# Softplus by one ScalarE function, four channel blocks in one visit, in a Mamba layer

**Trace summary.** One profiled execution on the slowest core, in us unless ns is written; L12 is line 12 of the kernel. 1 busy time (PEld: TensorE's weight loads), 2 busy tenths in 40 slices (PEclk: granted clock), 3 DMA queues, 4 the chain that ended last, 5 costly groups with the idle time before them and its releaser, 6 DMA issues. The chain is left out here.

```text
span 1121.7 us, 17415 instructions; the slowest of 8 cores (1115.0 to 1121.7 us)
## 1 busy us (share of the span) xinstructions
PE 984.3 (88%) x6736; PEld 732.3 (65%) x6736; DVE 922.7 (82%) x971; ACT 674.4 (60%) x1111; POOL 832.5 (74%) x509
## 2 busy tenths in 40 slices
PE   4588989998999899999999999999899896898434
PEld 1156757766776687677767776777688685775312
DVE  3278799988998999889889988898998884667886
ACT  2675487568757965786578558856875431433314
POOL 0386699979987998799879978997899882131521
PEclk9788999999999999999999999999999998899757
DMA  5400122023201410150015002400160013410000
GB/s 140 147 5 1 30 96 94 1 59 123 85 1 40 146 43 1 40 180 9 1 40 188 1 1 59 169 11 10 40 202 11 1 48 105 137 39 1 2 0 19
DMA packets 39873, 65.11 MB, mean 58 GB/s; under 512 B 21616, under 2 KB 28528, under 8 KB 35056
## 3 DMA queue, kind: packets, MB, share of 16 engines
q1 hardware_dynamic: 39792, 64.01, 18.4%
HBM read 60.07 MB, written 3.93 MB: 57 GB/s over the span
## 5 line engine op out<-in xcount | busy, mean ns | idle before, releaser
L1030 POOL TENSOR_TENSOR m_h<-m_h,m_c_b 128x1024 f32<-128x1024 f32 x255 | 598.3, 2372 | 89.1 <-DVE m_h L1132 88.9
L1132 DVE TENSOR_TENSOR_SCAN m_h<-arena,m_bu 128x1024 f32<-128x1024 f32 x256 | 571.0, 2270 | 38.9 <-PE m_bu L498 33.2
L840 ACT ACTIVATE arena<-m_delta,m_a_neg 128x504 f32<-128x504 f32 x512 | 335.1, 710 | 49.1 <-DVE m_h L1132 49.0
L498 PE MATMUL m_bu<-arena,m_duT 64*128 64x256 f32 x2048 | 273.9, 401 | 33.6 <-DVE m_h L1132 33.3
L522 PEld LDWEIGHTS m_y<-m_ident,m_h 128*128 128x128 f32 x2048 | 232.1, 142 | 72.7 <-issue 61.7
L522 PE MATMUL m_y<-m_ident,m_h 128*128 128x128 f32 x2048 | 273.2, 277 | 0.1
L498 PEld LDWEIGHTS m_bu<-arena,m_duT 64*128 64x128 f32 x2048 | 186.9, 190 | 91.2 <-DVE m_h L1132 53.3
L1049 POOL TENSOR_TENSOR arena<-m_ident,m_bT 128x1024 f32<-128x1024 f32 x32 | 61.3, 1914 | 19.7 <-ACT m_bT L909 19.7
L576 PE MATMUL m_bank_q<-m_w_in,m_xg 128*128 128x128 f32 x512 | 63.7, 278 | 3.2 <-DVE m_sz L1181 3.2
L576 PEld LDWEIGHTS m_bank_q<-m_w_in,m_xg 128*128 128x128 f32 x512 | 60.7, 194 | 3.8 <-DVE m_sz L1181 3.5
L662 PE MATMUL m_bank_q<-m_w_out,m_sz 128*128 128x256 f32 x224 | 53.0, 379 | 0.0
(11 more groups left out here) (345 smaller groups left out, 1293.6 us busy)
## 6 DMA issues: line engine op xcount, KB each, us to landing
m_c_b<-c_scr SPq DMA_DIRECT2D x32, 1024.0 KB, 6.7
m_xg<-in_xT SPq DMA_DIRECT2D x32, 128.0 KB, 3.4
m_xtok<-in_x SPq DMA_DIRECT2D x8, 512.0 KB, 6.9
m_cg<-in_cT SPq DMA_DIRECT2D x8, 512.0 KB, 6.4
w_ternary<-m_tern_w SPq DMA_DIRECT2D x8, 256.0 KB, 3.1
t_w<-w_ternary SPq DMA_DIRECT2D x2, 1024.0 KB, 8.3
m_w_in<-in_w_in SPq DMA_DIRECT2D x2, 512.0 KB, 6.1
m_tern_w<-in_w_fc SPq DMA_DIRECT2D x4, 256.0 KB, 3.3
```

What stands on the lines that cost most here:

```text
L498: last = nc.tensor.matmul(out, duT[rows, k % 3, tau, :], diag[rows, (4 * j + nq) % DIAG_RING, tau], start=True, stop=True)
L840: nc.scalar.activation(dA[:, block_no % DA_RING, :, n, :, 1:], by_tile(delta[:, k % DELTA_RING, :])[:, :, :, 1:], ACT.Exp, scale=a_neg[:, ...
L1030: nc.gpsimd.tensor_tensor(h[:, s % H_RING], h[:, s % H_RING], c_b[:, nq].rearrange("p n (h b t) -> p h b n t", h=2, t=P)[:, half], ALU.mul ...
L1132: nc.vector.tensor_tensor_scan(h[:, s % H_RING].rearrange("p b n t -> p (b n t)"), dA[:, block_no % DA_RING, half * 2:half * 2 + 2].rearra ...
```

**Starting point.**

| what | value |
|---|---|
| time before, median of 3 runs | 1124.13 us (1123.39 to 1124.76) |
| span of the profiled execution, slowest core | 1121.7 us |
| spans of the 8 cores | 1115.0 to 1121.7 us |
| PE (TensorE) busy | 984.3 us, 88% |
| DVE (VectorE) busy | 922.7 us, 82% |
| POOL (GpSimd) busy | 832.5 us, 74% |
| ACT (ScalarE) busy | 674.4 us, 60% |
| scans on DVE | 256 of 2270 ns mean, 571.0 us |
| weighings on POOL | 255 of 2372 ns mean, 598.3 us |

**Reference program.**

```python
dt = jnp.einsum('blr,dr->bdl', dt, W_dt)
delta = jax.nn.softplus(dt + b_dt[None, :, None])
A = -jnp.exp(A_log)

def step(state, inp):
    d_t, b_t, c_t, u_t = inp
    dA = jnp.exp(d_t[..., None] * A)
    state = dA * state + (d_t * u_t)[..., None] * b_t[:, None, :]
    y_t = jnp.einsum('bdn,bn->bd', state, c_t)
    return (state, y_t)
```

**Patch.** Delta is made by one ScalarE function, Softplus, which reads a product in its PSUM bank and writes `delta`. The functions before it on ScalarE, both operations on VectorE and the addition on GpSimd are gone, with their semaphores. All four blocks stand in slot 23 on ScalarE, between two table loads (one for Softplus, one for the table of Exp and Tanh). TensorE makes the products of blocks 0 and 1 in slots 20 and 22 as before, and those of blocks 2 and 3 in slot 23, each when the block two before it has left its bank. Waits on `picked` become waits on `delta_ready`. Two buffers that the last group uses for weights get tiles of their own.

```diff
-        PE_DELTA, ACT_DELTA, ACT_LOG, DVE_DELTA, POOL_DELTA = (20, 22, 26, 28), (21, 23, 26, 29), (22, 25, 27, 30), (23, 25, 27, 31), (23, 25, 27, 31)
+        PE_DELTA, ACT_DELTA = (20, 22, 23, 23), 23
...
-                    if m in PE_DELTA:
-                        c = PE_DELTA.index(m)
+                    for c in range(CI):
+                        if m != PE_DELTA[c]:
+                            continue
...
                         if c >= 2:
 
-                            pe.wait_ge(picked, 4 * g + c - 1)
+                            pe.wait_ge(delta_ready, 4 * g + c - 1)
                         nc.tensor.matmul((bank_p, bank_r)[c % 2][:], w_dt[:, c * P:(c + 1) * P], dtr[:], start=True, stop=True).then_inc(dpre_ready, 1)
...
-                        nc.scalar.activation(ab[:, c % 2, :], bank[:], ACT.Abs, bias=b_dt[:, c:c + 1]).then_inc(abs_done, 1)
-                        nc.scalar.activation(delta[:, k % DELTA_RING, :], bank[:], ACT.Relu, bias=b_dt[:, c:c + 1]).then_inc(relu_done, 1)
-                    if m in ACT_LOG:
...
-                        nc.scalar.activation(small[:], ab[:, c % 2, :], ACT.Relu, bias=small_bias[:]).then_inc(small_done, 1)
-                        act.wait_ge(relu_done, k + 1)
-                        nc.scalar.activation(bank[:], ab[:, c % 2, :], ACT.Exp, scale=-1.0).then_inc(exp_done, 1)
-                        act.wait_ge(exp_done, k + 1)
-                        nc.scalar.activation(sq[:], bank[:], ACT.Square, scale=3.0 ** -0.5, bias=square_bias[:]).then_inc(square_done, 1)
-                        nc.scalar.activation(ab[:, c % 2, :], bank[:], ACT.Ln, bias=1.0).then_inc(log_done, 1)
...
+                    if m == ACT_DELTA:
+                        nc.scalar.preload_act_table_set("softplus")
+                        for c in range(CI):
+                            k, bank = 4 * g + c, (bank_p, bank_r)[c % 2]
+                            act.wait_ge(dpre_ready, k + 1)
+                            if k >= DELTA_RING:
+
+                                act.wait_ge(du_ready, k - DELTA_RING + 1)
+                            nc.scalar.activation(delta[:, k % DELTA_RING, :], bank[:], ACT.Softplus, bias=b_dt[:, c:c + 1]).then_inc(delta_ready, 1)
+                        nc.scalar.preload_act_table_set("exp_and_others")
...
-                                nc.gpsimd.tensor_tensor(delta[:, k % DELTA_RING, :], delta[:, k % DELTA_RING, :], ab[:, c % 2, :], ALU.add).then_inc(delta_ready, 1)
...
-                        nc.vector.scalar_tensor_tensor(bank[:], sq[:], 13.0 / 16, bank[:], ALU.add, ALU.mult).then_inc(poly_done, 1)
...
-                        nc.vector.copy_predicated(ab[:, c % 2, :], small[:].bitcast(mybir.dt.uint16), bank[:]).then_inc(picked, 1)
```

More of the change, by code:

```diff
@@ L32 @@
 LN_EPS = 1e-5
-LOG_SMALL = 4.852030263919617
 DI, NS, RANK, KC = 512, 16, 128, 4
@@ L299, in mamba @@
         hv = hand.part["hv"].rearrange("p (r t) -> p r t", r=2)
[L300 to L303, removed]
+        late_wg, late_wh = sb("late_wg", [P, GT]), sb("late_wh", [P, GT // 2])
         ud = sb("skip", [P, 2, GT])
@@ L329, in mamba @@
         own_c, own_xT = xg[:, NG % 2], u[:, CI * (NG - 1) % U_RING - 2:CI * (NG - 1) % U_RING]
-        own_wg, own_wh = sq[:].rearrange("p (k d) -> p k d", k=KD), small[:].bitcast(F32).rearrange("p (h d) -> p h d", h=2)
+        own_wg, own_wh = late_wg[:].rearrange("p (k d) -> p k d", k=KD), late_wh[:].rearrange("p (h d) -> p h d", h=2)
         out_of = lambda q: bu[q // 2][:, q % 2 * GT:q % 2 * GT + DM]
@@ L333, in mamba @@
         (in_ready, hv_ready, conv_step, conv_done, th_ready, u_ready, z_ready, tz_ready, zgated, dt_ready, dt_copied, bc_ready, bc_copied, bT_ready, bT_copied,
-         dpre_ready, abs_done, relu_done, exp_done, small_done, square_done, log_done, poly_done, picked, delta_ready, du_ready, duT_ready,
+         dpre_ready, delta_ready, du_ready, duT_ready,
          duT_copied, diag_ready) = sem(
             "in_ready hv_ready conv_step conv_done th_ready u_ready z_ready tz_ready zgated dt_ready dt_copied bc_ready bc_copied bT_ready bT_copied "
-            "dpre_ready abs_done relu_done exp_done small_done square_done log_done poly_done picked delta_ready du_ready duT_ready "
+            "dpre_ready delta_ready du_ready duT_ready "
             "duT_copied diag_ready")
@@ L415, in _ @@
                         sp.wait_ge(u_ready, CI * NG)
-                        sp.wait_ge(picked, CI * NG)
                         sp.wait_ge(skip_scaled, CI * (NG - 1))
@@ L530, in turn_back @@
                     if c == 0:
-                        pe.wait_ge(picked, 4 * (i + 1) + 4)
+                        pe.wait_ge(delta_ready, 4 * (i + 1) + 4)
                     if c == 1:
@@ L555, in inputs @@
                     elif e == 1 and g:
-                        pe.wait_ge(picked, 4 * g)
+                        pe.wait_ge(delta_ready, 4 * g)
                     if e >= 2 and g:
@@ L627, in pre_piece @@
                             if c == 0:
-                                pe.wait_ge(picked, 4 * g + 3)
+                                pe.wait_ge(delta_ready, 4 * g + 3)
                             else:
@@ L924, in pre_piece @@
-                    if m in ACT_LOG:
[L925 to L930, removed]
-                        nc.scalar.activation(small[:], ab[:, c % 2, :], ACT.Relu, bias=small_bias[:]).then_inc(small_done, 1)
-                        act.wait_ge(relu_done, k + 1)
-                        nc.scalar.activation(bank[:], ab[:, c % 2, :], ACT.Exp, scale=-1.0).then_inc(exp_done, 1)
-                        act.wait_ge(exp_done, k + 1)
-                        nc.scalar.activation(sq[:], bank[:], ACT.Square, scale=3.0 ** -0.5, bias=square_bias[:]).then_inc(square_done, 1)
-                        nc.scalar.activation(ab[:, c % 2, :], bank[:], ACT.Ln, bias=1.0).then_inc(log_done, 1)
-                        if c == CI - 1:
-                            nc.scalar.preload_act_table_set("exp_and_others")
+                    if m == ACT_DELTA:
[7 more added lines that the diff above has]
+                        nc.scalar.preload_act_table_set("exp_and_others")
@@ L1162, in pre_piece @@
                         nc.vector.scalar_tensor_tensor(u[:, k % U_RING, :], bank[:], 1.0, hv[:, k % 2, :], ALU.add, ALU.mult).then_inc(u_ready, 1)
[L1164 to L1169, removed]
-                        nc.vector.scalar_tensor_tensor(bank[:], sq[:], 13.0 / 16, bank[:], ALU.add, ALU.mult).then_inc(poly_done, 1)
-                        dve.wait_ge(poly_done, k + 1)
-                        dve.wait_ge(small_done, k + 1)
-                        nc.vector.copy_predicated(ab[:, c % 2, :], small[:].bitcast(mybir.dt.uint16), bank[:]).then_inc(picked, 1)
                 def scan_piece(j, m):
@@ L1233, in finish @@
                     nc.vector.tensor_tensor(flat, flat, bank_q[:, 0:2 * P], ALU.add).then_inc(sc_added, 1)
-                nc.vector.memset(square_bias[:], -3.0 ** 0.5 / 4)
-                nc.vector.memset(small_bias[:], -LOG_SMALL)
                 nc.vector.memset(eps[:], LN_EPS)
```

**Forecast.** The prediction took GpSimd as the limit where the change acts. From 1124 us it subtracted 7 us for seven groups and 11 us before the first scan, giving 1106 us, range 1092 to 1120 us.

**Outcome.** Run time went down by 1.2%.

The changed kernel takes 1110.82 us (median of 4 runs, 1108.76 to 1111.46) against 1123.87 us for the kernel before (4 runs, 1123.39 to 1124.76). The ratio is 0.988, with a 95% interval of 0.9866 to 0.9894: 13 us, or 1.2%, faster.

What follows compares the result with a forecast made beforehand.

Steps and rivals of the forecast that it cites:

- the start: Before the first scan, where nothing overlaps the delta chain: first scan near 51 us instead of 62.25, 11 us gained.
- 0.69 us per function: On ScalarE, each Softplus was priced like an Abs, at 0.69 us.
- two products at the lower clock: Before the first scan, two TensorE products were assumed to run at a low clock; no separate size given.
- The table loads: On ScalarE, around the Softplus functions: a table load was priced at 1.28 us.
- the net gain of a visit: In each of seven groups, 5.1 + 0.4 - 4.4, about 1 us gained; 7 us in all.
- GpSimd's additions: GpSimd's removed addition in the delta stretch: 1.28 us per block, 5.1 us per group saved.
- 0.4 us of idle it had: GpSimd's idle in the kernel before, 0.4 us per group, counted as a gain.
- 4.4 us of new idle: GpSimd waiting at the new visit, from 472.8 us until the next scan ends near 477.2 us: about 4.4 us lost.
- the way to a slower kernel: Costly Softplus or lowered TensorE clock: 8 us GpSimd idle per visit, 18 us lost, about 1131 us; slower given 0.12.
- its likeliest sum: Whole kernel: 1124 - 7 - 11 = 1106 us, from seven visits and the work before the first scan.
- the limit behind the visit: GpSimd was held to be the limit where the change acts, busy 14.00 of 14 us in the delta stretch.
- ScalarE's saving: Six ScalarE functions of about 0.69 us per channel block shrunk to one: worth little by itself.

**Why the prediction came out right in its time and wrong in its parts.**

A group is one of the 8 groups of 512 tokens, and a visit is the place in it where ScalarE makes the four Softplus between two table loads.

**The main cause.** The 13 us are the start. Before the first scan the old delta chain runs alone: six ScalarE functions per block, VectorE's two, then TensorE's next product. With Softplus the first scan starts at 49.18 us instead of 62.25. The kernel before with the new delta for the first group alone took 1110.24 us, the whole change 1110.82. The prediction put this term at 11 us; it measured 13.1 between the slowest cores, 12.2 between the medians of the cores. The step was sized by taking 0.69 us per function, with two products at the lower clock. The functions took that: Softplus reading PSUM took 685 to 689 ns in the median, where the Abs took 682 to 688. The Trainium skill, "ScalarE activation tables: per-element evaluation and per-set limits", section "What a function is on this engine", says that with the same operands an instruction costs the same whichever table it reads; these rows agree. The products did not run at the lower clock: they took 1.12 and 1.02 us here, against 1.75 and 1.92 where the clock had fallen.

**The table loads.** They were priced at 1.28 us each, and took that: the load at 450.04 us ends at 451.32 and Softplus starts at 451.33. The Trainium skill, "ScalarE: Activation LUTs", section "What ACT_TABLE_LOAD costs", puts a switch at about 2.66 us, as it counts a drain of some 1.38 us with the load. The trace shows no such gap: the load begins 0.02 us after the function before it ends.

**The step that failed: the net gain of a visit.** The prediction was 5.1 us of GpSimd's additions, plus 0.4 us of idle it had, minus 4.4 us of new idle, so 1 us in each of seven visits and 7 us in all. The new idle was mis-sized in most visits, both ways. In the first visit it was 1.95 us and the visit gained 4.0 us. In the second it was 4.30 us on the slowest core, near the 4.4 forecast. In the other five it was 6.00 us, since TensorE's granted clock falls after its pause of 3.04 us, and the two products that everything waits for take 1.75 and 1.92 us instead of 1.12 and 1.02. The period of those groups is then 109.3 us against a mean of 109.1 before (five periods in 545.4 us): no gain, a loss of 0.2 us each. The prediction named this clock as the way to a slower kernel, with 8 us of idle per visit, and left it out of its likeliest sum. That it is the clock was shown by giving TensorE 20 transpositions to do in its pause: the clock stayed at 1.00, the period fell to 107.6 us and the kernel took 1096.86 us. At that clock the idle is 4.29 us, and the period is 1.0 us below the 108.6 us that the kernel before needs where its own clock is at 1.00, and 1.5 us below its mean. So from the second visit on the forecast's sum holds at the full clock, and failed by the clock that it assumed.

**What limits.** The prediction took GpSimd for the limit behind the visit: it is 14.00 of 14 us busy there after the change too. Over a whole group it has room: 96.9 of 108.6 us were busy before. The prediction held ScalarE's saving to be worth little by itself; no run tested that alone. TensorE's wait inside the visit stood against the saving, more strongly than forecast: with all four products made before the visit (which leaves the right delta of two blocks out, with the same amount of work) the period fell to 104.3 us and the kernel took 1073.62 us, 37 us below the changed kernel. Of those 5.0 us per group 1.7 are the clock and 3.3 the wait together with the two products inside the visit.

**What the sum left out.** The stages after Mamba were taken to be untouched. Their instructions are, yet from the last mark of the Mamba stage (the last addition to `s_acc` of the table) to the end the slowest core takes 206.5 us instead of 201.2, others of the same run 199.2 (core 1). The windows of that stretch on core 5 and on core 1:

```profile
902.20:1108.70 206.50, 135.47 (x962) 99.71 (x959) 137.60 (x298) 62.39 (x97) 55.69 (x103) 0.77 0.14 45
901.00:1100.20 199.20, 128.81 (x962) 94.47 (x959) 137.48 (x298) 62.38 (x97) 55.70 (x103) 0.80 0.14 46
```

The counts are the same, TensorE's busy time and its granted clock (0.77 and 0.80) are not. Why the clock was lower on one core was not tested. The Mamba stage had gained 18 us between the two slowest cores, the forecast's sum, but from other parts: 13.1 from the start, 4.0 from the first visit, about 1 from the rest together. Then 5 us went back behind it. So it is in part luck that the time fell inside the range: 2 us too little at the start stand against 7 us for visits that the final time doesn't show.

**What to carry to other kernels.**

Before deciding that several short visits should become one, look at which other engine has to come back inside it. A round trip through an in-order queue holds up everything that is queued behind it: here the wait, two products behind it and a clock that fell cost 5.0 us in each of five groups, as much as the saved work. Price matmuls behind a pause of TensorE at both clock levels, and treat work ahead of the steady loop as a term of its own: in this kernel nothing overlapped it, and a saving there counted in full. Judge a term by the median core as well as by the slowest, which takes in whatever else went wrong on one core.

**What the hardware showed that was not expected.**

The same pause of 3.04 us, behind the same instructions, left the granted clock at 1.00 in group 2 and let it fall in the later groups of the slowest core; on cores 1, 2 and 4 it fell in group 2 already. Weight loads for the products in that visit took 0.34 us instead of 0.19 and the clock over 4 us was 0.64. So the two products behind such a pause cost 2.1 or 3.7 us, and only a trace told which. Filling it with 2.4 us of useless transpositions held the clock.

The cores also drifted apart: before, seven cores lay within 1118.3 to 1121.7 us (the eighth at 1115.0); after, the eight lie between 1098.1 and 1108.7 us with the same program, and the metric takes the last of them. Of the 10.6 us between the first and the last, 7.4 lie behind the Mamba stage, where their granted clocks were 0.80 and 0.77, and 2.1 ahead of the first scan. That the clock makes all of this spread is not shown.
